# Decoder layer on eight cores: input terms of pair 3 and attention's scaling on TensorE, one convolution on GpSimd

## The chip, the cores and the metric

One Trainium2 chip, all 8 cores, each with its own half of one of four sequences. The metric is the device time of the slowest core in microseconds.

## The reference

Each row of 256 tokens passes a state-space layer, a cross attention and a quantized feed-forward layer, each followed by a normalization. Cut to what matters here:

```python
hs = silu(conv(x @ Win[:DI].T, Wconv) + bconv)          # depthwise, K = 4 taps
dt_in, B, C = split(hs @ Wx.T)                          # 128, 16, 16
dt = softplus(dt_in @ Wdt.T + bdt)
h = exp(A * dt) * h + (dt * B) * hs                     # scan over time, for each of 512 channels x 16 states
y = (sum over 16 states of h * C + hs * D) * silu(gate)
x = layernorm(x + y @ Wout.T)
attention = softmax(q @ k.T)                            # over the 256 rows of ctx
x = layernorm(x + x @ attention.T)
x = layernorm(x + bitlinear(silu(bitlinear(x, W1)), W2))  # weights to -1, 0, 1, inputs to 8 bits
```

## The kernel before, in words

A core holds 256 time steps (T): its own 128 tokens (M) and the 128 before them, from which only the state is wanted. Channels lie on the 128 partitions, so the 512 channels are four chunks. The 16 states are taken in 8 pairs. A step of the main loop is one pair of one chunk: 32 steps, step = chunk x 8 + pair. All engines walk the same slots s = 0 to 35, each with a list of side tasks at given slots (`PE_AT`, `ACT_AT`, `DVE_AT`, `POOL_AT`); the order within an engine is written out by hand and waits are on semaphores.

In a step, ScalarE makes the two decays exp(A dt) (L721). TensorE makes the input terms u times B: `uT` against a diagonal matrix of B, into one of four PSUM banks in turn (L457). VectorE scans both states at once over 512 elements (L1024). GpSimd multiplies the last 128 times of both states by C (`hc`, L874). TensorE adds the two products into the chunk's `y` bank, four slots later (`LAG_Y`, L477). At a chunk's end VectorE multiplies `y` by the gate (`z`, L1032), TensorE transposes it (L505), ScalarE copies it (L727) and TensorE multiplies it by Wout (L514).

For pairs 3 and 7 (`POOL_PAIRS`, from step 7 on: steps 7, 11, 15, 19, 23, 27 and 31) GpSimd makes the terms itself, `ub` = u times B rows that a DMA has spread over the partitions (L862), three slots ahead (`POOL_LEAD`), and the scan reads them from SBUF.

The head: SyncE's queue loads the inputs in order (L277 to L289), `w1` last of the first lot. TensorE projects chunks 0, 3, 1, 2 (L324). For chunks 0, 1, 2 ScalarE applies the last tap (L633) and VectorE the three earlier ones (L925), chunks 1 and 2 interleaved (L1116). For chunk 3 ScalarE copies the projection (`raw3`, L643) and TensorE applies the four taps with diagonal matrices made by GpSimd (L341, L823); ScalarE takes silu from its bank (L649). Then TensorE makes `xdt` and `bc` of the four chunks (L354, L363; `ORDER` = 0, 3, 1, 2), VectorE copies `xdt` (L945), TensorE makes `dt` in three parts (L400), ScalarE softplus (L660), VectorE `u` = dt hs (L985). B is transposed (L372), and VectorE makes the diagonals of pairs 0 and 1 (L967), GpSimd those of pairs 2 to 6 (L835). C and B rows go to DRAM and come back spread over the partitions (L292 to L301). ScalarE loads another table before and behind each use of softplus (L763, L765, L768, L771). VectorE sums |w1| in four pieces at slots 1 to 4 (L979).

The attention: exp with its sum at ScalarE's slot 17 (L673), 1/sum on VectorE at 16 (L999), `ex` scaled by it on GpSimd at 16 (L843), four transposes on TensorE at 21 (L422), a copy to `G` (L679), and the identity added to `G` on GpSimd at 22 (L849), so that one product with `G` gives x + x attention (L493, L431).

The end: after step 31's scan VectorE makes the last `hc` (L1045). TensorE's queue has, in this order, y of step 29, `acc_vG` (L493), y of 30, `acc_v` (L499), y of 31. Gating, a transpose and a copy of chunk 3 follow, then one product of 512 columns that completes both halves of the bank `acc` (L523), and VectorE's statistics of both halves (L1051, L1052). Fourteen filler products keep TensorE running (L486). The quantized layer comes after.

## Time and profile before

| | us |
|---|---|
| three timed runs, median (lowest to highest) | 90.17 (90.09 to 90.75) |
| the profiled execution | 90.94 |
| its span, slowest core (core 7) | 89.1 |
| spans of the eight cores | 86.5 to 89.1 |
| mean granted TensorE clock of the cores | 0.981 to 1.000 |

PE is TensorE, PEld its weight load, DVE VectorE, ACT ScalarE, POOL GpSimd, SP SyncE. Times are counted from the span's start. A float32 matrix product is two records in the profile, a transpose of this kernel one. A busy time is the sum of an engine's instructions; the chain goes back from the last instruction, at each step to what released it. All rows are of core 7.

### The profile page before, as it was taken

To read this page: it belongs to the slowest core of one execution; us is meant where nothing else is said; L and a number is where in the kernel's file an instruction comes from. 1 tells how busy PE (TensorE), PEld (TensorE's weight loads), DVE (VectorE), ACT (ScalarE), POOL (GpSimd) and SP (SyncE) were. 2 spreads that over 40 slices of the span, in tenths; PEclk is the share of its full clock that TensorE was granted. 3 is DMA by queue.
4 is the path that set the end of the run, shared out by engine and by line. 5 is a ranking of instruction groups with operands and counts; after the bars stand their busy time and mean duration, and the time that the engine had idled before them with its cause. 6 is when DMAs were issued, how large, how long until landed. Compare 5 with 4: busy or idle time off the path is not lost.

```text
span 89.1 us, 1141 instructions; the slowest of 8 cores (86.5 to 89.1 us)
## 1 busy us (share of the span) xinstructions
PE 69.6 (78%) x335; PEld 48.3 (54%) x335; DVE 64.3 (72%) x111; ACT 60.0 (67%) x126; POOL 47.9 (54%) x69
## 2 busy tenths in 40 slices
PE   4269999998999757929998778898794969598700
PEld 4156885466658435828886458665591824143400
DVE  1015256177999999999999999997999118829460
ACT  4063346699999693999989999999881057063200
POOL 2018300003999396863869999999999402201020
...
GB/s 15 242 140 292 302 294 220 4 4 3 85 305 334 265 389 100 7 0 0 0 0 0 4 0 7 0 0 0 0 0 0 0 0 0 0 0 0 0 0 59
DMA packets 3213, 6.84 MB, mean 77 GB/s; under 512 B 500, under 2 KB 1928, under 8 KB 2952
## 3 DMA queue, kind: packets, MB, share of 16 engines
...
q10 hardware_dynamic: 144, 0.13, 0.5%
q8 instruction: 2, 0.03, 0.2%
...
## 4 chain that ended last, share of the span: by engine, by line
PE 25%; POOL 19%; issue 18%; ACT 15%; DVE 14%; DMA 5%; POOLq 1%; DVEq 0%; ACTq 0%
POOL hc L874 15%; ACT decay L721 7%; PE bank L324 7%; DVE h L1024 5%; DMA win<-in_win 5%; PE bank L457 3%; PE bank L354 2%; PE bank L477 2%; POOL ub L862 2%; PE bank L341 2%; ACT L771 1%; ACT L768 1%; ACT L765 1%; ACT dt L660 1%; PE bank L363 1%
## 5 line engine op out<-in xcount | busy, mean ns | idle before, releaser
L874 POOL TENSOR_TENSOR hc<-h,Cb 128x256 f32<-128x256 f32 x31 | 27.1, 893 | 4.7 <-DVE h L1024 4.4
L1024 DVE TENSOR_TENSOR_SCAN h<-decay,bank 128x512 f32<-128x512 f32 x25 | 29.2, 1200 | 0.5 <-PE bank L457 0.5
L721 ACT ACTIVATE decay<-dt,negA 128x255 f32<-128x255 f32 x64 | 28.1, 499 | 0.0
L457 PE MATMUL bank<-diag_B,uT 128*128 128x256 f32 x100 | 25.8, 384 | 0.6 <-issue 0.3
L457 PEld LDWEIGHTS bank<-diag_B,uT 128*128 128x128 f32 x100 | 17.3, 190 | 3.7 <-DVE diag_B L967 0.7
L477 PE MATMUL bank<-ident,hc 128*128 128x128 f32 x64 | 12.6, 283 | 5.3 <-POOL hc L874 5.3
L477 PEld LDWEIGHTS bank<-ident,hc 128*128 128x128 f32 x64 | 7.7, 141 | 11.0 <-POOL hc L874 9.7
L835 POOL TENSOR_TENSOR diag_B<-ident,Bt 128x512 f32<-128x512 f32 x5 | 5.0, 1043 | 11.8 <-DVE diag_B L967 11.8
L1024 DVE TENSOR_TENSOR_SCAN h<-decay,ub 128x512 f32<-128x512 f32 x7 | 10.0, 1434 | 0.5 <-POOL ub L862 0.5
L862 POOL TENSOR_TENSOR ub<-u,Bb 128x512 f32<-128x512 f32 x7 | 8.9, 1278 | 1.5 <-DMA Bb<-b_rows 1.5
L324 PE MATMUL bank<-xT,win 128*128 128x256 f32 x16 | 6.6, 596 | 2.4 <-DMA win<-in_win 2.4
L324 PEld LDWEIGHTS bank<-xT,win 128*128 128x128 f32 x16 | 4.8, 313 | 4.1 <-DMA xT<-in_xT 2.7
L925 DVE SCALAR_TENSOR_TENSOR conv<-bank,vec,conv 128x255 f32<-128x255 f32 (+2 forms) x9 | 4.1, 479 | 3.6 <-ACT conv L633 3.3
L486 PE MATMUL bank<-w1q,identb 128*128 128x512 bf16 x27 | 6.2, 379 | 0.0
L727 ACT ACTIVATE zT<-bank 128x128 f32<-128x128 f32 x4 | 1.1, 278 | 5.1 <-PE bank L505 5.1
L486 PEld LDWEIGHTS bank<-w1q,identb 128*128 128x128 bf16 x27 | 2.6, 98 | 3.5 <-issue 0.6
L889 POOL TENSOR_TENSOR rstd<-vareps,mhalf 128x1 f32<-128x1 f32 x2 | 1.1, 554 | 5.3 <-DVE vareps L1107 5.3
L985 DVE TENSOR_TENSOR u<-dt,hs 128x256 f32<-128x256 f32 x4 | 2.6, 661 | 1.4 <-ACT dt L660 1.4
L919 DVE TENSOR_SCALAR negA<-negA 128x64 f32<-128x64 f32 x1 | 0.3, 292 | 4.5 <-ACT negA L753 4.5
L879 POOL TENSOR_TENSOR std<-vareps,phalf 128x1 f32<-128x1 f32 x1 | 0.6, 565 | 5.2 <-DVE vareps L1056 5.2
L633 ACT ACTIVATE conv<-bank,vec 128x256 f32<-128x256 f32 x3 | 1.7, 567 | 2.3 <-PE bank L324 2.3
L708 ACT ACTIVATE w1q<-w1f,nround 128x512 bf16<-128x512 f32 x4 | 2.9, 715 | 0.0
...
## 6 DMA issues: line engine op xcount, KB each, us to landing
w1f<-in_w SPq DMA_DIRECT2D x1, 1024.0 KB, 9.8
w2f<-in_w SPq DMA_DIRECT2D x1, 1024.0 KB, 12.0
...
```

The lines of the kernel that those rows point to most:

```text
L324: mm = nc.tensor.matmul(bank(name)[:, 0:T], win[:, c, k, :], xT[:, k, :], start=(k == 0), stop=(k == HK - 1))
L457: mm = nc.tensor.matmul(inputs(step).rearrange("p (j t) -> p j t", j=2)[:, :, half * M:(half + 1) * M], uT[:, c, half, :], diag_B[:, half, ...
L477: mm = nc.tensor.matmul(bank(f"y{c}")[:, 0:P], hc[:, step % HC_RING, j, :], ident[:, :], is_transpose=True, start=False, stop=(n + j == N ...
L486: nc.tensor.matmul(bank("y2"), identb[:, :], w1q[:, 0, 0:512], start=True, stop=True)
L708: nc.scalar.activation(out[:, piece(tile, i)], tile[:, piece(tile, i)], ACT.Sign, bias=nround[:, 0:1]).then_inc(done, 1)
L721: a = nc.scalar.activation(decay[:, step % DECAY_RING, j, 1:T], dt[:, c, 1:T], ACT.Exp, scale=negA[:, i:i + 1])
L835: nc.gpsimd.tensor_tensor(diag_B[:, :, n, :], ident[:, :].unsqueeze(1).unsqueeze(1).to_broadcast([P, 2, 2, P]), Bt[:, :, n].unsqueeze(3).t ...
L862: nc.gpsimd.tensor_tensor(ub[:, turn % 2, :, :], u[:, c, :].unsqueeze(1).to_broadcast([P, 2, T]), Bb[:, POOL_PAIRS.index(n // 2), :, :], A ...
L874: nc.gpsimd.tensor_tensor(hc[:, step % HC_RING, :, :], h[:, step % H_RING, :, M:T], Cb[:, n:n + 2, :], ALU.mult).then_inc(hc_ready, 1)
L925: return nc.vector.scalar_tensor_tensor(out=conv[:, c, j:T], in0=bank(f"proj{c}")[:, 0:T - j], scalar=vec[:, V_CONV + c * K + K - 1 - j:V_ ...
L985: nc.vector.tensor_tensor(u[:, c, :], dt[:, c, :], hs[:, c, :], ALU.mult).then_inc(u_ready[c], 1)
L1024: nc.vector.tensor_tensor_scan(h[:, step % H_RING, :, :].rearrange("p j t -> p (j t)"), decay[:, step % DECAY_RING, :, :].rearrange("p j t ...
```

## The change

- `POOL_PAIRS` is (7,): GpSimd makes the terms of steps 7, 15, 23 and 31 only; TensorE also those of 11, 19 and 27. B's rows that are spread by DMA halve.
- Chunk 3's convolution: ScalarE copies the projection and applies the last tap; GpSimd makes three scaled, shifted copies and adds them one by one. TensorE's four products and their diagonals go. VectorE does the taps of chunk 1, then of chunk 2.
- `ORDER` is (0, 1, 3, 2), `bc_input` follows each `dt_input`, `bc`'s transpose comes ahead of `dt_proj(1)`, and `dt_proj(2)` moves into slot 1 of the loop, behind the input terms.
- VectorE makes the diagonals of pair 0 only, and counts them by half; GpSimd makes those of pairs 1 to 6. The first two pieces of |w1| are summed ahead of the copy of `xdt`, and `w1` is loaded ahead of `wing`, `ctxT` and `wqk`.
- Attention: VectorE makes 1/sum and from it two diagonal matrices; TensorE multiplies `ex` by them in place of transposing and adds the identity by a product. GpSimd does neither any more.
- `acc` is two banks, each with its own 256 columns, completed one after the other with a semaphore count each; the statistics of one run once that one is complete. The filler goes to the bank of `q2T1` and waits for the last scan. `w2`'s second sign moves from slot 32 to 31.

```diff
-POOL_PAIRS = (3, 7)
-POOL_STEPS = [step for step in range(POOL_PAIRS[0] + 1, STEPS) if step % PAIRS in POOL_PAIRS]
+POOL_PAIRS = (7,)
+POOL_STEPS = [step for step in range(STEPS) if step % PAIRS in POOL_PAIRS]
...
-    ["proj3", "conv3", "q2T1"],
+    ["proj3", "q2T1"],
     ["dt1", "y1", "y3"],
-    ["bc", "y0", "y2"],
-    ["dt0", "gate", "energy", "vT", "acc"],
+    ["bc", "y0", "y2", "acc0"],
+    ["dt0", "gate", "energy", "vT", "acc1"],
...
-ORDER = (0, 3, 1, 2)
+ORDER = (0, 1, 3, 2)
...
-DVE_AT = {"u": {5: 1, 6: 2, 7: 3}, "w1_abs": {1: 0, 2: 1, 3: 2, 4: 3}, ...
+          "sign": ({16: 0, 19: 1, 21: 2, 22: 3}, {30: 0, 31: 1})}
+DVE_AT = {"u": {5: 1, 6: 2, 7: 3}, "w1_abs": {2: 2, 4: 3}, ...
...
-POOL_AT = {"att": 16, "G": 22}
-LOW_PAIRS = 2
+LOW_PAIRS = 1
...
             load("wdt", wdt[:, :], wdt_d)
+            load("w1", w1f[:, :], w1_d)
             load("wing", wing[:, :, :], wing_d)
             load("ctxT", ctxT[:, :], ctxT_d)
             load("wqk", wqk[:, :, :], wqk_d)
-            load("w1", w1f[:, :], w1_d)
...
-                if ORDER[i] == DC - 1:
-                    wait_read(pe, "conv3")
-                else:
-                    pe.wait_ge(hs_ready, TAPS.index(ORDER[i]) + 1)
+                pe.wait_ge(hs_ready, i + 1)
...
             def att_transpose():
-                pe.wait_ge(att_ready, 1)
+                pe.wait_ge(diag_srec_ready, 1)
                 wait_free(pe, "attT")
                 for t in range(HK):
                     for n in range(HK):
                         at = n * H + t * P
-                        mm = nc.tensor.transpose(bank("attT")[:, at:at + P], ex[:, t, n * P:(n + 1) * P], ident[:, :])
+                        if n == t:
+                            nc.tensor.matmul(bank("attT")[:, at:at + P], ident[:, :], ident[:, :], start=True, stop=False,
+                                             skip_group_check=True)
+                        mm = nc.tensor.matmul(bank("attT")[:, at:at + P], ex[:, t, n * P:(n + 1) * P], diag_srec[:, t, :],
+                                              start=(n != t), stop=True, skip_group_check=True)
                 mm.then_inc(full("attT"), 1)
 
             def wout_G():
 
-                pe.wait_ge(G_ready, 1)
+                wait_read(pe, "attT")
...
-                if step < LOW_PAIRS:
-                    pe.wait_ge(diag_low_ready, step + 1)
-                elif step < HIGH_PAIRS:
+                if LOW_PAIRS <= step < HIGH_PAIRS:
                     pe.wait_ge(diag_high_ready, step - LOW_PAIRS + 1)
...
-                    wait_read(pe, ("bcT", "uT0", "conv3", "xdt")[turn])
+                    wait_read(pe, ("bcT", "uT0", "proj3", "xdt")[turn])
                 for half in range(2):
+                    if step < LOW_PAIRS:
+                        pe.wait_ge(diag_low_ready, half + 1)
...
             def fill(task):
 
                 if task == "acc":
-                    wait_read(pe, "y2")
+                    pe.wait_ge(h_ready, STEPS)
                 for _ in range(FILL[task]):
-                    nc.tensor.matmul(bank("y2"), identb[:, :], w1q[:, 0, 0:512], start=True, stop=True)
+                    nc.tensor.matmul(bank("q2T1"), identb[:, :], w1q[:, 0, 0:512], start=True, stop=True)
...
-                nc.tensor.matmul(bank("acc"), zT[:, DC - 1, :], wout2[:, :, :].rearrange("p a h -> p (a h)"), start=False,
-                                 stop=True, skip_group_check=True).then_inc(full("acc"), 1)
+                for a in (1, 0):
+                    nc.tensor.matmul(bank(f"acc{a}")[:, 0:H], zT[:, DC - 1, :], wout2[:, a, :], start=False, stop=True,
+                                     skip_group_check=True).then_inc(acc_ready, 1)
...
-            conv3()
-            dt_input(0)
-            bc_input(0)
-            for i in range(1, DC):
+            for i in range(DC):
                 dt_input(i)
-            bc_input(1)
+                bc_input(i)
             dt_proj(0)
-            bc_input(2)
-            bc_input(3)
+            bc_transpose()
             dt_proj(1)
-            bc_transpose()
             u_transpose(0)
-            dt_proj(2)
             for s in SLOTS:
...
+                if s == PE_AT["dt"]:
+                    dt_proj(2)
...
-                wait_read(act, f"proj{c}")
+                if c == DC - 1:
+                    act.wait_ge(taps3_done, K - 1)
+                else:
+                    wait_read(act, f"proj{c}")
...
-            def read_raw3():
+            def read_proj3():
+
                 wait_full(act, "proj3")
-                nc.scalar.copy(raw3[:, :], bank("proj3")[:, 0:T]).then_inc(read("proj3"), 1)
-
-            def silu3():
-
-                wait_full(act, "conv3")
+                nc.scalar.copy(raw3[:, :], bank("proj3")[:, 0:T]).then_inc(raw3_ready, 1)
                 c = DC - 1
-                nc.scalar.activation(hs[:, c, :], bank("conv3")[:, 0:T], ACT.Silu,
-                                     bias=vec[:, V_BCONV + c:V_BCONV + c + 1]).then_inc(read("conv3"), 1)
+                nc.scalar.activation(conv[:, c, :], bank("proj3")[:, 0:T], ACT.Identity,
+                                     scale=vec[:, V_CONV + c * K + K - 1:V_CONV + c * K + K],
+                                     bias=vec[:, V_BCONV + c:V_BCONV + c + 1]).then_inc(read("proj3"), 1)
...
-            read_raw3()
+            read_proj3()
+            silu(0)
             first_tap(1)
             first_tap(2)
-            silu(0)
-            silu3()
             silu(1)
+            silu(3)
             silu(2)
...
+            def taps3():
+
+                pool.wait_ge(raw3_ready, 1)
+                for j in range(1, K):
+                    i = V_CONV + (DC - 1) * K + K - 1 - j
+                    a = nc.gpsimd.tensor_scalar(tap3[:, j - 1, j:T], raw3[:, 0:T - j], vec[:, i:i + 1], 1.0, ALU.mult,
+                                                ALU.mult)
+                link(a)
+                wait_read(pool, "proj3")
+                for j in range(1, K):
+                    nc.gpsimd.tensor_tensor(conv[:, DC - 1, j:T], conv[:, DC - 1, j:T], tap3[:, j - 1, j:T],
+                                            ALU.add).then_inc(taps3_done, 1)
+                    if j < K - 1:
+                        pool.wait_ge(taps3_done, j)
+
+            def skip_diagonals():
...
-            def normalize_att():
-                pool.wait_ge(srec_ready, 1)
-                for t in range(HK):
-                    a = nc.gpsimd.tensor_scalar(ex[:, t, :], ex[:, t, :], srec[:, t:t + 1], 1.0, ALU.mult, ALU.mult)
-                a.then_inc(att_ready, 1)
-
-            def add_identity():
-                wait_read(pool, "attT")
-                for n in range(HK):
-                    a = nc.gpsimd.tensor_tensor(G[:, n, n * P:(n + 1) * P], G[:, n, n * P:(n + 1) * P], ident[:, :],
-                                                ALU.add)
-                a.then_inc(G_ready, 1)
...
-            def B_diagonals(pair):
-                for n in range(2 * pair, 2 * pair + 2):
-                    for half in range(2):
-                        a = nc.vector.tensor_scalar(diag_B[:, half, n, :], ident[:, :], Bt[:, half, n:n + 1], None, ALU.mult)
+            def first_B_diagonals(half):
+                for n in range(2):
+                    a = nc.vector.tensor_scalar(diag_B[:, half, n, :], ident[:, :], Bt[:, half, n:n + 1], None, ALU.mult)
                 a.then_inc(diag_low_ready, 1)
...
-                nc.vector.reciprocal(srec[:, :], ssum[:, :]).then_inc(srec_ready, 1)
+                link(nc.vector.reciprocal(srec[:, :], ssum[:, :]))
+                for t in range(HK):
+                    a = nc.vector.tensor_scalar(diag_srec[:, t, :], ident[:, :], srec[:, t:t + 1], None, ALU.mult)
+                a.then_inc(diag_srec_ready, 1)
...
-                wait_full(dve, "acc")
-                both = bank("acc").rearrange("p (a h) -> p a h", a=2)
-                nc.vector.bn_stats(stats[:, 1, :], both[:, 1, :])
-                link(nc.vector.bn_stats(stats[:, 0, :], both[:, 0, :]))
+                dve.wait_ge(acc_ready, 1)
+                nc.vector.bn_stats(stats[:, 1, :], bank("acc1")[:, 0:H])
+                dve.wait_ge(acc_ready, 2)
+                link(nc.vector.bn_stats(stats[:, 0, :], bank("acc0")[:, 0:H]))
...
-            earlier_taps(1, 2)
+            earlier_taps(1)
+            earlier_taps(2)
+            abs_w1(0)
+            abs_w1(1)
             read_xdt()
-            dt_times_hs(0)
             read_bc()
             read_bcT()
-            B_diagonals(0)
+            dt_times_hs(0)
+            first_B_diagonals(0)
             read_uT0()
-            B_diagonals(1)
+            first_B_diagonals(1)
...
```

## Rows read from the trace of the kernel before

**Rows 1.** Page, part 1: busy us, share of the span, instructions.

```profile
PE 69.6 (78%) x335; PEld 48.3 (54%) x335; DVE 64.3 (72%) x111; ACT 60.0 (67%) x126; POOL 47.9 (54%) x69
```

**Rows 2.** Page, part 4: the chain's shares by engine and line.

```profile
POOL hc L874 15%; ACT decay L721 7%; PE bank L324 7%; DVE h L1024 5%; DMA win<-in_win 5%; PE bank L457 3%; PE bank L354 2%; PE bank L477 2%; POOL ub L862 2%; PE bank L341 2%; ACT L771 1%; ACT L768 1%; ACT L765 1%; ACT dt L660 1%; PE bank L363 1%
```

**Rows 3.** Windows 48.0 to 68.6 us: length, engines' busy us, clock, DMA.

```profile
48.00:68.60 20.60, 16.80 (x94) 12.33 (x92) 20.04 (x23) 18.34 (x41) 20.60 (x24) 1.00 0.01 1
```

**Rows 4.** The chain in order of time: start us, us, what (passes).

```profile
5.22 6.55 PE bank L324 x16
11.77 1.72 PE bank L341 x8
...
42.26 0.22 PE bank L477 x2
42.48 0.87 PE bank L457 x4
...
66.82 2.34 POOL hc L874 x2
...
71.43 0.30 DVE z L1032
...
73.70 0.43 DVE stats L1051
74.13 0.34 DVE stats L1052
```

**Rows 5.** VectorE in time, 61 to 69.5: start, busy, what [idle before].

```profile
61.26 0.29 DVE L1032 TENSOR_TENSOR z<-bank,g 128x128 f32<-128x128 f32 x1
62.01 1.73 DVE L1024 TENSOR_TENSOR_SCAN h<-decay,ub 128x512 f32<-128x512 f32 x1 [0.46 <-POOL ub L862]
...
67.31 1.33 DVE L1024 TENSOR_TENSOR_SCAN h<-decay,ub 128x512 f32<-128x512 f32 x1
68.67 0.76 DVE L1045 TENSOR_TENSOR hc<-h,Cb 128x256 f32<-128x256 f32 x1
```

**Rows 6.** GpSimd in order of time, 62.7 to 64.1 us.

```profile
62.61 1.66 POOL L874 TENSOR_TENSOR hc<-h,Cb 128x256 f32<-128x256 f32 x1
```

**Rows 7.** Line L874: ns minimum/median/maximum, first and last start.

```profile
L874 POOL TENSOR_TENSOR hc<-h,Cb x31: 723/732/1656, 26.6 to 69.1; 128x256 f32<-128x256 f32 x31
```

**Rows 8.** Groups by line and form: busy us, mean ns, idle before.

```profile
L1024 DVE TENSOR_TENSOR_SCAN h<-decay,bank 128x512 f32<-128x512 f32 x25 | 29.2, 1200 | 0.5 <-PE bank L457 0.5
...
L862 POOL TENSOR_TENSOR ub<-u,Bb 128x512 f32<-128x512 f32 x7 | 8.9, 1278 | 1.5 <-DMA Bb<-b_rows 1.5
...
L835 POOL TENSOR_TENSOR diag_B<-ident,Bt 128x512 f32<-128x512 f32 x5 | 5.0, 1043 | 11.8 <-DVE diag_B L967 11.8
...
L979 DVE TENSOR_REDUCE wsum<-w1f 128x1 f32<-128x512 f32 x4 | 2.6, 660 | 0.0
```

**Rows 9.** VectorE in order of time, 9 to 22.5 us.

```profile
12.41 2.44 DVE L925 SCALAR_TENSOR_TENSOR conv<-bank,vec,conv 128x255 f32<-128x255 f32 x5 [0.53 <-ACT conv L633]
16.13 0.42 DVE L945 COPY dtin<-bank 128x256 f32<-128x256 f32 x1 [1.28 <-PE bank L354]
...
20.63 0.86 DVE L967 TENSOR_SCALAR diag_B<-ident,Bt 128x128 f32<-128x128 f32 x4
21.95 1.22 DVE L1024 TENSOR_TENSOR_SCAN h<-decay,bank 128x512 f32<-128x512 f32 x1 [0.46 <-PE bank L457]
```

**Rows 10.** ScalarE in order of time, 9 to 66 us.

```profile
14.49 0.80 ACT L639 ACTIVATE hs<-conv 128x256 f32<-128x256 f32 x2 [0.49 <-DVE conv L925]
...
26.34 2.50 ACT L721 ACTIVATE decay<-dt,negA 128x255 f32<-128x255 f32 x6
...
64.89 0.90 ACT L721 ACTIVATE decay<-dt,negA 128x255 f32<-128x255 f32 x2
```

**Rows 11.** DMA issues: KB each, us from issue to landing.

```profile
w1f<-in_w SPq DMA_DIRECT2D x1, 1024.0 KB, 9.8
```

**Rows 12.** Line L985: ns minimum/median/maximum, first and last start.

```profile
L985 DVE TENSOR_TENSOR u<-dt,hs x4: 397/464/1320, 17.9 to 33.7; 128x256 f32<-128x256 f32 x4
```

More of the change, by code:

```diff
@@ L83 @@
 SLOTS = range(0, STEPS + LAG_Y)
-PE_AT = {"vG": STEPS + 1, "v": STEPS + 2, "gate": 3, "uT": {6: 1, 8: 2}, "qk": 9, "wsum1": 10, "energy": 11, "zT": {15: 0, 24: 1, 28: 2},
+PE_AT = {"vG": STEPS + 1, "v": STEPS + 2, "dt": 1, "gate": 3, "uT": {6: 1, 8: 2}, "qk": 9, "wsum1": 10, "energy": 11, "zT": {15: 0, 24: 1, 28: 2},
          "wsum2": 17, "add_z": {20: 0, 26: 1, 30: 2}, "attT": 21, "wg": 31}
@@ L145, in decoder_layer @@
         raw3 = sb("raw3", [P, T])
+        tap3 = sb("tap3", [P, K - 1, T])
         bc = sb("bc", [BC_ROWS, T])
@@ L162, in decoder_layer @@
         srec = sb("srec", [P, HK])
+        diag_srec = sb("diag_srec", [P, HK, P])
         G = sb("G", [P, HK, H])
@@ L334, in gate @@
                 mm.then_inc(full("gate"), 1)
-            def conv3():
-                pe.wait_ge(const_ready, 1)
-                wait_read(pe, "proj3")
-                for j in range(K):
-                    mm = nc.tensor.matmul(bank("conv3")[:, j:T], diag_conv[:, K - 1 - j, :], raw3[:, 0:T - j],
-                                          start=(j == 0), stop=(j == K - 1))
-                mm.then_inc(full("conv3"), 1)
             def dt_input(i):
@@ L819, in constants @@
                                         ALU.mult, ALU.mult).then_inc(mask_ready, 1)
+            def taps3():
[12 more added lines that the diff above has]
+            def skip_diagonals():
                 pool.wait_ge(ld["ident"], 16)
-                for k in range(K):
-                    i = V_CONV + (DC - 1) * K + k
-                    a = nc.gpsimd.tensor_scalar(diag_conv[:, k, :], ident[:, :], vec[:, i:i + 1], 1.0, ALU.mult, ALU.mult)
-                a.then_inc(const_ready, 1)
                 for c in range(DC):
@@ L891, in _ @@
             constants()
+            taps3()
+            skip_diagonals()
             B_diagonals()
@@ L1056, in second_norm @@
                 nc.vector.tensor_tensor(vareps[:, 0:1], mv[:, 1, 1:2], eps2[:, :], ALU.add).then_inc(var_ready, 1)
-                link(nc.vector.tensor_scalar(xc[:, :], both[:, 1, :], mv[:, 1, 0:1], None, ALU.subtract))
+                link(nc.vector.tensor_scalar(xc[:, :], bank("acc1")[:, 0:H], mv[:, 1, 0:1], None, ALU.subtract))
                 link(nc.vector.tensor_reduce(amax[:, :], xc[:, :], AX.X, ALU.max, apply_absolute_value=True))
```

24 lines of the change are left out of this document (10 added, 14 removed).

## The prediction

> **What bounds the kernel now.** I read the page's busy shares first, then the chain that ended last, then the windows of the recurrence, and only then single engines in order of time. The shares name no bound: TensorE stands highest with 78% and GpSimd lowest with 54% [rows 1]. The chain does: GpSimd's products `hc` (L874) hold 15% of the span, more than any other line [rows 2]. Between 48.0 and 68.6 us GpSimd is busy for 20.60 of 20.60 us, VectorE for 20.04, ScalarE for 18.34, TensorE for 16.80 [rows 3]. So in the second half of the scan GpSimd is full, VectorE nearly so, and TensorE has 3.8 us to spare. What GpSimd does too late is seen at the end: the last scan starts at 67.31 and has ended by 68.67, but GpSimd's `hc` of the last two of its steps runs until 69.16, and behind it stand 2.2 us of TensorE work in one queue (L477, L493, L477, L499, L477) before VectorE can gate chunk 3 at about 71.4 [rows 4, 5].
>
> Why is GpSimd full? An `hc` takes 732 ns at the median, but one started during a scan that reads `ub` took 1.66 us [rows 6, 7]: two engines want SBUF operands together, and one stands still until the other is through. The opposite order is there too: the scan of step 27 was 0.46 us late for `ub` and took 1.73 us against 1.20 for the mean scan that takes its terms from a bank [rows 5, 8]. Each GpSimd pair so costs GpSimd 1.28 us of product and about 0.9 us of standing still, and VectorE 0 to 1.1 us.
>
> The profiled execution took 90.94 us, its span 89.1; the median of the three timed runs is 90.17, so a saving is taken from the profile's times and the forecast is that saving off 90.17.
>
> **The head, up to the first scan (21.95 us now).** TensorE's convolution of chunk 3 (8 passes, 1.72 us [rows 4]) goes. Its replacement on GpSimd: it can start when ScalarE has copied `proj3` at 9.4. Three scaled copies of 128x255 at about 0.46 (estimate between the 128x256 and smaller forms of GpSimd) and three chained additions at `hc`'s 0.73 and some 0.05 of waiting end at 13.2. The bounds: additions at half (12.1) and all six at the 1.28 of an `ub` product (17.4). ScalarE wants it after silu(1) at about 13.3, so it is hidden in my value and would cost 3 us at the dear bound. VectorE's taps of chunks 1 and 2, now one after the other, take 6 x 0.49 from 11.40 and have no 0.5 us hole in the middle (12.41 plus 2.44 ends at 14.85 now [rows 9]): 14.45. silu(2) then ends at 14.9 in place of 15.3 [rows 10]. `xdt` is full 0.8 later, 15.7, and VectorE reads it not at 16.13 [rows 9] but at 15.75. In front of that read now stand two sums of `w1`, 0.66 each at 0.57 spacing [rows 8]: 14.45 to 15.7, just inside the hole. They need `w1`, which lands 9.8 us after an issue at 6.6, so at 16.4 [rows 11]; moved ahead of 768 KB of other loads it should be 2.5 us earlier (1792 KB came in the 5.5 us after `wdt`, 326 KB per us), 13.9 to 14.5. There is no slack: each us later is a us on the path. I take 0; the bounds are 0 and +1.5.
>
> From here the path shortens by its order: `bc_input(2)`, `bc_input(3)` and `dt_proj(1)` no longer stand ahead of the transposes of `bc` and `u0`, and only one pair's diagonals are made before the first terms, split so that half 0 starts on the first two. My times: dt0 full 17.0, softplus to 17.5, `u0` 18.0, two diagonals 18.4, transposes 18.5, copy 18.9, last two diagonals 19.3 (four take 0.86 [rows 9]), terms done 20.0. The first scan starts at 20.05 in place of 21.95 [rows 9]: **1.9 us saved.** Pair 1's diagonals now come from GpSimd (first of six, 1.04 each [rows 8]), at 20.4, so the second scan waits 0.25 us for them; it costs nothing later, see next.
>
> **Scans 1 to 7.** Two sums of `w1` fewer would save 1.15 more, but ScalarE does not follow: decays 0 to 3, then a table load, three softplus, a table load, and the pair of step 4 starts at 26.34 [rows 10]. All that moves only by the 0.35 us by which dt0 is earlier, to 26.0, so scan 4 starts at 26.9 in place of 28.8. Saved so far stays 1.9. `dt_proj(2)`, moved behind the second terms, is 0.87 us of TensorE (4 passes) at 21.3 to 22.1 and is ready before ScalarE asks at 23.4. GpSimd's own diagonals end at 25.4 in place of 26.6, the `C` rows (stored 2 us earlier) are there. Up to scan 8 I give 0.2 for luck with the products `u`, one of which took 1320 ns beside GpSimd [rows 12] against 397 for the least: 2.1.
>
> **Scans 8 to 15.** Step 11's terms come from TensorE: GpSimd loses 2.2 us of load, the scan 0.2. A step is for TensorE 0.87 (4 passes of terms) and 0.22 (2 of `y`) [rows 4] against 1.11 between bank scans, so a full chunk is 7 x 0.87 + 8 x 0.22 + about 0.8 of skip, transpose and `add_z` = 8.6, against VectorE's 7 x 1.11 + 1.3 + 0.2 = 9.3. It keeps up, but around the query and key work it has 0.87 more to do before the transpose of z0, which ScalarE waits for: 0.9 us of ScalarE's lead go. Saved at scan 12: 2.25.
>
> **The attention part.** GpSimd loses 0.9 (scaling `ex`) and 0.9 (identity); TensorE does 12 passes for 4, 0.9 more, at slot 21, hidden by its slack. VectorE gets the path's share: a link after the reciprocal and two diagonals of 128x128, 2 x 0.22 + 0.1 by the spacing in [rows 9]. They are made as GpSimd's held-up `hc` runs; the bounds are no wait and one `hc` each (1.46), as `u` shows that such a wait exists [rows 12]. I take 0.4, since one `hc` is half through. Saved at scan 16: 2.25 - 0.55 - 0.4 = 1.3.
>
> **Scans 16 to 31.** From 47.97 to 67.31 are now 19.3 us for 15 scans. New: 14 x 1.115 + 1.33 (step 23 still from `ub`) + 0.55 for the mean of `w2` + 0.18 + 0.18 for two gatings + 0.33 for `vT` = 18.2. So 1.1 more; it is the late, stretched scan 27 [rows 5]. Saved at scan 31: 2.4. ScalarE's last decays end at 65.78 now [rows 10] and 1.3 to 1.8 earlier then, 64.0 to 64.5, against a scan 31 at 64.9: it is next in line, with half a us of air.
>
> **The end.** `hc` of step 30 starts as scan 30 ends, so scan 31 waits for it: it ends at 66.6 in place of 68.6, VectorE's last `hc` 0.76 later [rows 5] at 67.4, two passes of TensorE, z at 67.85 in place of 71.43. The 2.2 us queue behind GpSimd is worked off before. Saved: 3.6. Then the sum `acc` is finished in two halves, so the first statistics run beside the second half's passes; the 0.34 of L1052 [rows 4] goes: 3.95. The 15 us behind are unchanged. **90.17 - 3.95 = 86.2 us** (profiled: 87.0).
>
> The Trainium skill ("SBUF — State Buffer", section "Who interferes with whom") says that the port pair shared by VectorE and GpSimd is an exclusive lock which a VectorE instruction with two SBUF inputs takes, and a `tensor_scalar` in a two-port mode as well. The trace agrees on the first (1.66 against 0.73). By the second part each of the two new diagonals would wait for an `hc`; that makes the second rival below.
>
> **Rivals.**
> A, ScalarE sets the end. For it: it is busy 18.34 of 20.60 us [rows 3], its decays lead scan 31 by only 1.5 us, and it gains just 1.3 where it waits for z0's transpose. Against: its last decays land before the scan asks. If TensorE's extra terms cost it another 0.8 us there, scan 31 moves out by about as much: 87.0.
>
> B, the new diagonals stand still for two whole `hc`, 1.46 for 0.40: 87.3. Against: scan 16 to 31 has waits that may swallow part.
>
> C, the head misses: `w1` lands at 15.5 to 16, or GpSimd's convolution is at its dear bound. 1 to 1.5 us back: 87.2 to 87.7. For it: no slack in [rows 11].
>
> D, slower than before: TensorE's clock. At the start 16 passes of 256 columns took 6.55 us, 0.41 each; eight right after took 1.72, 0.215 each [rows 4]: half the rate, 1.2 for 2.4 GHz, though the granted clock reads 1.00 in both. Without the convolution, TensorE stands idle between 12.7 and 13.4 and in pieces up to 20.4. If the rate fell back there, a step would take 2.2 us and not 1.1 of TensorE, and each step so run costs 1.05; from four steps on nothing of the gain is left, and eight give 94.6. Against: in the kernel now it stands idle from 38.0 to 39.6 and goes on at 0.87 for four passes.
>
> E, the change doesn't do what it says: the tail lag stays since GpSimd, still with four `ub` and their collisions, is late again. Its load per chunk would be 8 x 0.70 + 1.25 + 0.9 = 7.75 for 9.3 us, so little speaks for it; only the head, scan 27 and the halves remain: 88.5.
>
> **The numbers.** Forecast 0.50, A 0.13, B 0.12, C 0.13, E 0.05, D 0.04; the other 0.03 is a larger gain (ScalarE's lead grows too), 85.0. The range 85.0 to 88.0 holds the forecast with its bounds, A, B and C. What a measurement here can tell from no change is about 1%, 0.9 us: faster 0.94 (all but D and half of a bad mix of C with E), same 0.03, slower 0.03.
>
> **What would show it.** First scan at 20.0 to 20.1 and scan 4 at 26.9 right behind its decays; `w1`'s sums without a hole ahead of `dtin`; three adds on GpSimd ended by 13.3; `hc` within 0.2 us of its scan's end in most steps, with some 0.9 us of idle per chunk on GpSimd; diagonals of `srec` at 0.28 each (B: 0.7 and more); gating of chunk 3 some 4.3 us after scan 30's start and not 5.5. Wrong would be: TensorE's passes at 0.43, GpSimd still 20 of 20 us busy, or scans waiting for L721.

## The result and the profile after

The changed kernel took 87.71 us at the median of four runs (87.56 to 89.11) against 90.22 (90.09 to 90.75) of the kernel before beside it: ratio 0.9705, 95% interval 0.9652 to 0.9758. That is some 2.6 us saved, where 3.95 were forecast; 86.2 us were forecast, and 87.7 lies near the upper end of the range. Medians here are of all runs of a kernel, ratios of the fast runs alone: in a slow one the cores of a die run over 1% longer at a lower clock. The profiled execution took 87.84 us with a span of 86.0; all rows of after are of core 2.

Busy shares of the page, to be read against [rows 1]:

```profile
PE 69.0 (80%) x348; PEld 50.1 (58%) x349; DVE 64.0 (74%) x109; ACT 60.2 (70%) x127; POOL 43.0 (50%) x65
```

The window of the recurrence, to be read against [rows 3] (stretch, its length, busy us of PE, PEld, DVE, ACT and POOL, granted clock, DMA share, GB/s):

```profile
48.00:66.00 18.00, 17.54 (x109) 14.94 (x107) 17.90 (x22) 17.97 (x41) 13.43 (x18) 1.00 0.01 1
```

GpSimd was busy for all of its time and is now for 13.4 of 18.0 us. No engine took its place alone: ScalarE, VectorE and TensorE are each within 3% of full. The groups by line show the same [rows 8]:

```profile
L1016 DVE TENSOR_TENSOR_SCAN h<-decay,bank 128x512 f32<-128x512 f32 x28 | 32.6, 1203 | 2.0 <-PE bank L450 1.9
...
L866 POOL TENSOR_TENSOR hc<-h,Cb 128x256 f32<-128x256 f32 x31 | 24.3, 795 | 11.5 <-DVE h L1016 11.5
```

GpSimd now stands idle for 11.5 us ahead of its products `hc`, waiting for scans. The end, VectorE in order of time:

```profile
66.11 1.66 DVE L1016 TENSOR_TENSOR_SCAN h<-decay,ub 128x512 f32<-128x512 f32 x1
67.80 0.42 DVE L1037 TENSOR_TENSOR hc<-h,Cb 128x256 f32<-128x256 f32 x1
68.76 0.29 DVE L1024 TENSOR_TENSOR z<-bank,g 128x128 f32<-128x128 f32 x1 [0.53 <-PE bank L470]
70.60 0.43 DVE L1042 BATCH_NORM_STATS2 stats<-bank 128x6 f32<-128x256 f32 x1 [1.55 <-PE bank L518]
71.03 0.43 DVE L1044 BATCH_NORM_STATS2 stats<-bank 128x6 f32<-128x256 f32 x1
```

Chunk 3 is gated 0.96 us after VectorE's `hc` starts; before, the same distance was 2.8 us [rows 4, 5].

**Where the time went, by stages.** The first product of the head starts 4.0 to 5.5 us into the span, by core and run, which blurs a per cent of the total. From there on stages can be compared. The table gives the time between starts, worked out from the traces, as the mean of the eight cores of one profiled execution; "end" is from the gating of chunk 3 to the copy of the output.

| kernel | first product to scan 0 | 0 to 8 | 8 to 12 | 12 to 16 | 16 to 31 | 31 to z | end | sum |
|---|---|---|---|---|---|---|---|---|
| before | 16.25 | 14.15 | 7.06 | 4.52 | 19.33 | 4.13 | 15.08 | 80.52 |
| after | 15.58 | 14.63 | 6.91 | 5.76 | 17.97 | 2.65 | 14.75 | 78.26 |
| forecast change | -1.9 | -0.2 | -0.15 | +0.95 | -1.1 | -1.2 | -0.35 | -3.95 |
| measured change | -0.67 | +0.48 | -0.15 | +1.24 | -1.36 | -1.48 | -0.33 | -2.26 |
| a0, as after | 15.63 | 14.42 | 6.91 | 5.76 | 17.97 | 2.65 | 14.75 | 78.10 |
| a1, sums late | 15.41 | 14.35 | 6.91 | 5.76 | 17.97 | 2.65 | 14.76 | 77.81 |
| a7, order | 15.14 | 14.50 | 6.91 | 5.76 | 17.97 | 2.65 | 14.75 | 77.69 |
| a12, conv on PE | 16.20 | 14.63 | 6.91 | 5.76 | 17.97 | 2.65 | 14.76 | 78.89 |
| a8, ub waits | 16.31 | 14.10 | 6.91 | 5.76 | 17.97 | 2.65 | 14.75 | 78.45 |
| b1, before with pairs | 16.24 | 13.99 | 6.91 | 4.68 | 18.22 | 2.65 | 15.08 | 77.76 |
| a2, pairs 3 and 7 | 15.65 | 14.09 | 7.05 | 5.76 | 18.51 | 3.05 | 14.75 | 78.84 |
| a3, attention back | 15.96 | 14.51 | 6.91 | 4.68 | 18.22 | 2.65 | 14.75 | 77.69 |
| a5, diagonals ACT | 16.10 | 14.37 | 6.91 | 4.68 | 18.80 | 2.65 | 14.75 | 78.27 |
| a10, four edits | 14.96 | 13.91 | 6.91 | 4.69 | 18.23 | 2.65 | 14.76 | 76.11 |
| a11, zT0 later | 14.98 | 13.91 | 6.91 | 4.52 | 17.97 | 2.65 | 14.75 | 75.70 |

Columns from scan 8 on repeat to 0.02 us between kernels with the same code there; the first one does not. Six kernels with the head of after (after, a0, a2, a3, a5, a8) have 15.58 to 16.31 there, mean 15.87. Most of that spread can be taken apart. The first product to the end of the last silu, where loads are still landing, differs by about a us between cores. Behind the last silu the parts of the head repeat, with two exceptions that the next table shows (us, worked out from the traces, mean of the cores, range over cores in brackets where it is more than 0.03):

| head | last silu to `xdt` full | `xdt` full to its copy `dtin` | `dtin` to scan 0 | sum |
|---|---|---|---|---|
| before, b1 | 0.80 | 0.04 | 5.83 | 6.67 |
| forecast | 0.8 | 0.05 | 4.30 | 5.15 |
| after | 1.71 | 0.26 (0.04 to 1.07) | 4.45 | 6.42 |
| a0, a2, a3, a5, a8 | 1.69 to 1.71 (1.53 to 1.72) | 0.26 to 0.59 (0.04 to 1.57) | 4.45, in eight cores 5.12 to 5.65 | 6.60 to 7.03 |
| a1 | 1.71 | 0.04 | 4.46 | 6.21 |
| a7, a10, a11 | 0.95 | 0.04 | 4.80 | 5.79 |
| a12 | 2.59 (2.49 to 2.80) | 0.07 (0.04 to 0.30) | 4.46 | 7.12 |

The first exception is the wait for `w1` ahead of `dtin`. The second is TensorE's clock, seen in 8 of the 40 cores of a0, a2, a3, a5 and a8: it fell to half rate behind that wait. The slowest core of a5, TensorE in order of time, then the window of its first terms:

```profile
16.85 0.67 PE L390 MATMUL bank<-dtin,wdt 128*128 128x256 f32 x2 [1.56 <-DVE dtin L944]
19.82 3.78 PE L451 MATMUL bank<-diag_B,uT 128*128 128x256 f32 x8 [0.52 <-DVE uT L987]
```

```profile
19.80:23.00 3.20, 3.18 (x8) 2.50 (x9) 1.42 (x3) 3.18 (x9) 2.76 (x3) 0.50 0.75 154
```

The granted clock is 0.50 there (1.2 GHz for 2.4), the passes follow each other by 0.427 us for 0.216, and scan 0 comes 5.65 us behind `dtin` for 4.45. In each of the eight cores TensorE had stood idle for 0.25 to 1.56 us ahead of the products of `dtin`, while VectorE's sums waited for `w1`; other cores stood idle there for up to 1.35 us and kept the clock, so the traces give no more than that. The mean granted clocks of all runs point the same way: 0.973 or less in 21 of 192 cores of the six kernels with this head, in 16 of their 24 runs, and in none of 160 cores of a1, a7, a10, a11 and a12. The slowest core, which sets the time, was such a core in three of four runs of a2, a5 and a8 each and in one of a0, so these medians carry the cost.

All three shortfalls stand in the trace of after, the smallest first. Between scans 15 and 16, VectorE in order of time:

```profile
45.72 1.20 DVE L1016 TENSOR_TENSOR_SCAN h<-decay,ub 128x512 f32<-128x512 f32 x1
46.94 0.17 DVE L988 RECIPROCAL srec<-ssum 128x2 f32<-128x2 f32 x1
47.14 1.07 DVE L990 TENSOR_SCALAR diag_srec<-ident,srec 128x128 f32<-128x128 f32 x2
48.14 1.21 DVE L1016 TENSOR_TENSOR_SCAN h<-decay,bank 128x512 f32<-128x512 f32 x1
```

and GpSimd beside it:

```profile
45.88 2.25 POOL L866 TENSOR_TENSOR hc<-h,Cb 128x256 f32<-128x256 f32 x2 [0.38 <-DVE h L1016]
```

The scan from `ub` at 45.72 stretches the first `hc` to 1.56 us, so `hc` runs without a break until 48.13, and each of the two diagonals ends 0.08 us behind an `hc`. They take 0.38 and 0.77 us, 1.07 together, where the two of L956 take 0.48: a wait of 0.6 us, with 0.4 forecast and 1.46 in rival B. The Trainium skill ("SBUF — State Buffer", section "Who interferes with whom") says that a `tensor_scalar` can enter a two-port mode, in which it and GpSimd shut each other out of the shared ports for a whole instruction; the trace agrees by these two numbers. The same meeting of engines hits a product `u` in the stage from scan 4 to 8, GpSimd and VectorE in order of time:

```profile
28.83 1.28 POOL L854 TENSOR_TENSOR ub<-u,Bb 128x512 f32<-128x512 f32 x1
```

```profile
28.88 1.51 DVE L974 TENSOR_TENSOR u<-dt,hs 128x256 f32<-128x256 f32 x1
30.32 1.21 DVE L1016 TENSOR_TENSOR_SCAN h<-decay,bank 128x512 f32<-128x512 f32 x1
```

`u` started 0.05 us behind `ub` and took 1.51 us for its usual 0.4; the scan behind it paid. The largest shortfall, the head, is in the chain in order of time (start, us, what):

```profile
4.94 10.23 DMA w1f<-in_w
15.16 0.02 issue
15.19 0.76 DVE wsum L968 x2
15.95 0.44 issue
16.39 0.42 DVE dtin L935
```

The two sums wait for `w1`, which lands at 15.17, and VectorE reads `xdt` at 16.39 only (forecast: 15.75). Behind that stands a second cause, TensorE in order of time:

```profile
12.79 0.70 PE L343 MATMUL bank<-hs,wx 128*128 128x256 f32 x2 [0.80 <-ACT hs L633]
13.42 0.63 PE L352 MATMUL bank<-hs,wbc 128*48 128x256 f32 x2
13.98 0.70 PE L343 MATMUL bank<-hs,wx 128*128 128x256 f32 x2
14.61 0.63 PE L352 MATMUL bank<-hs,wbc 128*48 128x256 f32 x2
15.17 0.70 PE L343 MATMUL bank<-hs,wx 128*128 128x256 f32 x2
```

`dt_input` and `bc_input` in turn, 4 passes, repeat every 1.19 us, where four passes of terms take 0.87 [rows 4]. ScalarE was through with the last chunk's silu at 14.17, and `xdt` was full at about 15.87: 1.7 us later, where the forecast had 0.8, since the last `dt_input` stands behind the `bc_input` of the chunks before it.

GpSimd's convolution ended at 12.72 (forecast 13.2) and was hidden:

```profile
8.91 1.41 POOL L818 TENSOR_SCALAR tap<-raw,vec 128x255 f32<-128x255 f32 x3 [3.28 <-ACT raw L638]
10.40 2.32 POOL L823 TENSOR_TENSOR conv<-conv,tap 128x255 f32<-128x255 f32 x3
```

### The profile page after: what moved, and what is told of

It is laid out like the page before. It is cut to its first block, busy times and chain, and to the rows that moved or that the text cites. A ratio compares the mean times of both kernels' runs of the same rounds, so it can differ in the third digit from the quotient of the medians.

```text
span 86.0 us, 1158 instructions; the slowest of 8 cores (84.5 to 86.0 us)
## 1 busy us (share of the span) xinstructions
PE 69.0 (80%) x348; PEld 50.1 (58%) x349; DVE 64.0 (74%) x109; ACT 60.2 (70%) x127; POOL 43.0 (50%) x65
## 4 chain that ended last, share of the span: by engine, by line
PE 23%; issue 22%; POOL 16%; DVE 14%; DMA 12%; ACT 5%; SPq 4%; POOLq 1%; ACTq 0%
POOL hc L866 12%; DMA w1f<-in_w 12%; PE bank L450 10%; SPq L276 4%; DVE h L1016 4%; PE bank L470 3%; POOL ub L854 2%; PE bank L333 2%; PE bank L389 2%; DVE u L974 2%; ACT L757 1%; POOL diag_B L840 1%; ACT decay L713 1%; PE bank L508 1%; PE bank L424 1%
## 5 line engine op out<-in xcount | busy, mean ns | idle before, releaser
L1016 DVE TENSOR_TENSOR_SCAN h<-decay,bank 128x512 f32<-128x512 f32 x28 | 32.6, 1203 | 2.0 <-PE bank L450 1.9
L866 POOL TENSOR_TENSOR hc<-h,Cb 128x256 f32<-128x256 f32 x31 | 24.3, 795 | 11.5 <-DVE h L1016 11.5
L450 PE MATMUL bank<-diag_B,uT 128*128 128x256 f32 x112 | 29.1, 384 | 1.1 <-DVE uT L978 0.5
L450 PEld LDWEIGHTS bank<-diag_B,uT 128*128 128x128 f32 x112 | 19.4, 190 | 4.2 <-POOL diag_B L840 1.0
L325 PE MATMUL bank<-xT,win 128*128 128x256 f32 x16 | 5.4, 495 | 2.8 <-DMA win<-in_win 2.8
L1016 DVE TENSOR_TENSOR_SCAN h<-decay,ub 128x512 f32<-128x512 f32 x4 | 5.8, 1450 | 0.0
L854 POOL TENSOR_TENSOR ub<-u,Bb 128x512 f32<-128x512 f32 x4 | 5.1, 1278 | 0.0
L968 DVE TENSOR_REDUCE wsum<-w1f 128x1 f32<-128x512 f32 x4 | 2.6, 670 | 1.5 <-DMA w1f<-in_w 1.5
L343 PE MATMUL bank<-hs,wx 128*128 128x256 f32 x8 | 2.7, 418 | 0.8 <-ACT hs L633 0.8
L652 ACT ACTIVATE dt<-bank,vec 128x256 f32<-128x256 f32 x4 | 1.7, 471 | 2.2 <-PE bank L389 2.2
## 6 DMA issues: line engine op xcount, KB each, us to landing
w1f<-in_w SPq DMA_DIRECT2D x1, 1024.0 KB, 10.2
```

Of the source, the lines that this page charges most:

```text
L325: mm = nc.tensor.matmul(bank(name)[:, 0:T], win[:, c, k, :], xT[:, k, :], start=(k == 0), stop=(k == HK - 1))
L343: mm = nc.tensor.matmul(bank("xdt")[:, 0:T], wx[:, ORDER[i], :], hs[:, ORDER[i], :], start=(i == 0), stop=(i == DC - 1))
L450: mm = nc.tensor.matmul(inputs(step).rearrange("p (j t) -> p j t", j=2)[:, :, half * M:(half + 1) * M], uT[:, c, half, :], diag_B[:, half, ...
L854: nc.gpsimd.tensor_tensor(ub[:, turn % 2, :, :], u[:, c, :].unsqueeze(1).to_broadcast([P, 2, T]), Bb[:, POOL_PAIRS.index(n // 2), :, :], A ...
L866: nc.gpsimd.tensor_tensor(hc[:, step % HC_RING, :, :], h[:, step % H_RING, :, M:T], Cb[:, n:n + 2, :], ALU.mult).then_inc(hc_ready, 1)
L1016: nc.vector.tensor_tensor_scan(h[:, step % H_RING, :, :].rearrange("p j t -> p (j t)"), decay[:, step % DECAY_RING, :, :].rearrange("p j t ...
```

## The experiments

All of them compute the whole reference. Ratios are to the kernel before, run beside each.

**a0, the changed kernel once more.** No edit.

> The changed kernel once more, as the reference for the other kernels beside it. Every theory: 87.7 us, ratio 0.970 to the kernel before, within 0.3%.

88.46 us, ratio 0.9775 (0.9623 to 0.9927). The time is 0.8 us above the expected 87.7, but the interval holds 0.9705; in three of the four runs one core had a mean clock of 0.973 or less. The stages from scan 8 on are the same to 0.02 us.

**a1, the sums of `w1` back behind scans 0 to 3.**

```diff
-"w1_abs": {2: 2, 4: 3}
+"w1_abs": {1: 0, 2: 1, 3: 2, 4: 3}
...
             earlier_taps(2)
-            abs_w1(0)
-            abs_w1(1)
             read_xdt()
```

> Changed kernel, but all four sums of |w1| stand at slots 1 to 4 of the loop as before; the load order stays new. Theory 1 (the sums ahead of dtin wait for w1 and hold up the head): dtin begins right behind xdt, 0.5 to 0.8 us earlier counted from the first projection, the first scan as much, and the loop takes the two sums in VectorE's holes ahead of scans 1 and 4, so the total is 0.5 us lower, 87.2. Rival (the holes are needed: 2 x 0.57 come back in scans 1 to 4): the head is 0.5 earlier, scan 4 is not, total 87.7.

87.87 us, ratio 0.9739 (0.967 to 0.9807). First product to `dtin` 10.95 us at the mean against 11.02 to 11.56 in the kernels with the sums ahead. `dtin` follows the full `xdt` by 0.04 us in every core. So waiting for `w1` cost 0.2 to 0.55 us at the mean of a run and up to 1.5 us in a core, and with it went every fall of the clock. At the mean it is not most of what the head lacks. The expected 0.5 us off the total did not come against the kernel after (ratios 0.9739 and 0.9705); against a0, in the same set of runs, the median is 0.59 us lower, but the intervals of the ratios overlap.

**a7, a1 and another order of the head's products.** `xdt` is complete before `bc_input(2)` and `bc_input(3)`.

```diff
-            for i in range(DC):
+            for i in range(2):
                 dt_input(i)
                 bc_input(i)
+            dt_input(2)
+            dt_input(3)
+            bc_input(2)
+            bc_input(3)
             dt_proj(0)
```

> Changed kernel with the sums of |w1| in the loop and TensorE's products of the head as dt0 bc0 dt1 bc1 dt2 dt3 bc2 bc3. Theory 2 (xdt is late because each switch between the weights of 128 and of 48 columns costs 0.33 us and bc stands between the last two dt products): dtin begins 1.8 us behind the start of VectorE's last tap and not 2.7, and as dt_proj(0) then stands behind two bc products, the first scan gains only 0.2 to 0.3: total 87.3 to 87.5. Rival (xdt waits for silu of chunk 2 alone): dtin as in a1_sums_late, 2.7 behind the tap, total as there.

87.33 us, ratio 0.9657 (0.9591 to 0.9723). TensorE of core 6:

```profile
13.25 0.70 PE L343 MATMUL bank<-hs,wx 128*128 128x256 f32 x2 [0.65 <-ACT hs L637]
13.88 0.63 PE L352 MATMUL bank<-hs,wbc 128*48 128x256 f32 x2
14.44 1.13 PE L343 MATMUL bank<-hs,wx 128*128 128x256 f32 x4
15.51 1.06 PE L352 MATMUL bank<-hs,wbc 128*48 128x256 f32 x4
```

The copy of `xdt` starts 1.92 us after the last tap does (13.69 to 15.61), in a1 2.68, in every core. First product to `dtin` is 10.34 us, 0.61 less than in a1; 0.34 of it is given back up to scan 0, since `bc` comes later. With a10 and a11 three kernels have this head, at 14.96 to 15.14 us, all below the 15.58 to 16.31 of the head of after. By the parts behind the last silu the order is worth 0.76 us at `dtin` and 0.42 at scan 0 (6.21 to 5.79), and in the kernel after it is the larger part of what is wrong there.

**a12, chunk 3's convolution back on TensorE**, after the projections.

```diff
                 proj(c)
+            conv3()
             for i in range(DC):
...
-            taps3()
             skip_diagonals()
...
+                for k in range(K):
+                    i = V_CONV + (DC - 1) * K + k
+                    a = nc.gpsimd.tensor_scalar(diag_conv[:, k, :], ident[:, :], vec[:, i:i + 1], 1.0, ALU.mult, ALU.mult)
```

> Changed kernel, but TensorE convolves chunk 3 again with diagonals from GpSimd; the rest stays. Theory 2 (the head is TensorE's queue of dt and bc products, 1.19 us a pair): 1.72 us more stand in that queue and dtin is 1.0 to 1.3 later from the first projection, 88.8. Rival (they fit into the hole between the pair of chunk 0 and that of chunk 1, 0.8 us wide): 0.3 later or less, 87.9.

88.55 us, ratio 0.9769 (0.9731 to 0.9807). First product to `dtin` 11.74 us, above all six kernels with the head of after (11.02 to 11.56), but to scan 0 it is 16.20, inside their spread. TensorE of its slowest core:

```profile
11.17 1.88 PE L341 MATMUL bank<-raw,diag_conv 128*128 128x256 f32 x8
12.89 0.59 PE L354 MATMUL bank<-hs,wx 128*128 128x256 f32 x2
```

The eight passes stand ahead of `dt_input(0)`. `xdt` is full 2.59 us behind the last silu for 1.71, and the wait for `w1` is nearly hidden behind it, so scan 0 comes 0.70 us later than in after, counted from that silu (7.12 for 6.42). That is less than the 1.0 to 1.3 of the theory and more than the 0.3 of its rival.

**a8, GpSimd's first `ub` waits for `u1`.**

```diff
                 pool.wait_ge(u_ready[c], 1)
+                if turn == 0:
+                    pool.wait_ge(u_ready[1], 1)
```

> Changed kernel, but GpSimd's first ub (step 7) also waits for u1. Theory 3 (u1 took 1.5 us for 0.4 because ub had started 0.05 us before it, and GpSimd's wait is the cheaper one): u1 takes 0.4, scan 4 to 8 goes from 7.7 to 7.0 to 7.3 on the cores that lost the race. Rival (ub then collides with u2, or the scan of step 7 waits for it): 7.7 stays, in another place.

88.46 us, ratio 0.9694 (0.9608 to 0.9781). The products `u`, min/median/max in ns, in after and then in a8:

```profile
L974 DVE TENSOR_TENSOR u<-dt,hs x4: 391/409/1511, 18.2 to 32.9; 128x256 f32<-128x256 f32 x4
```

```profile
L976 DVE TENSOR_TENSOR u<-dt,hs x4: 399/467/673, 18.0 to 33.8; 128x256 f32<-128x256 f32 x4
```

The 1.51 us product is gone, and scan 4 to 8 takes 7.00 us in every core, where after had 7.72 and a0 7.49 (6.7 to 7.7) at the mean. The meeting of `ub` and `u1` costs 0.4 to 0.7 us. It shows in the stage and not in the ratio, as this run's head was the slowest of all (16.31): `w1` came late in it, and the clock fell in two of its cores.

**b1, the kernel before with the pair change alone.**

```diff
-POOL_PAIRS = (3, 7)
-POOL_STEPS = [step for step in range(POOL_PAIRS[0] + 1, STEPS) if step % PAIRS in POOL_PAIRS]
+POOL_PAIRS = (7,)
+POOL_STEPS = [step for step in range(STEPS) if step % PAIRS in POOL_PAIRS]
```

> Kernel before with POOL_PAIRS = (7,) alone. Theory 1 (pair 3 alone frees the second half): scan 16 to 31 falls from 19.3 to 18.2 or less, and scan 31 to the gate of chunk 3 from 4.1 to 2.7 to 3.2 us, so 2.0 to 2.5 us lower than before, nearly all of the measured gain. Rival (attention's 1.8 us on GpSimd and the moved orders are needed too): hc still trails by 1 us or more at the end and the gain is 1 us or less.

88.26 us, ratio 0.9736 (0.9662 to 0.9811), the sum of stages 77.76 us: 2.76 below before, and 0.5 below after. More than the 2.0 to 2.5 us expected: the pair change alone brings all of the gain. The rest of the change gives 0.66 in the head and 0.33 at the end, and takes 0.64 up to scan 8 and 1.08 at the diagonals, for 0.25 back in scans 16 to 31.

**a2, after with pairs 3 and 7 on GpSimd again.**

```diff
-POOL_PAIRS = (7,)
-POOL_STEPS = [step for step in range(STEPS) if step % PAIRS in POOL_PAIRS]
+POOL_PAIRS = (3, 7)
+POOL_STEPS = [step for step in range(4, STEPS) if step % PAIRS in POOL_PAIRS]
```

> Changed kernel, but GpSimd makes the terms of pair 3 as well (steps 7, 11, 15 ... 31). Theory 1 (taking pair 3 off GpSimd is what frees the second half): GpSimd is full again from step 16, hc falls 1 to 2 us behind its scans, scan 27 waits, and the gate of chunk 3 comes 1.0 to 1.5 us later: 88.9. Rival (with attention's work gone GpSimd has room for the three products, and TensorE is relieved of 2.6 us): within 0.3 us of 87.7. A second rival has 87.2, if TensorE's full queue is what sets the pace.

90.01 us, ratio 0.9896 (0.9713 to 1.0079). Scan 8 to 12 +0.14, 16 to 31 +0.54, 31 to z +0.40: 1.1 us, less than the 2.7 that the same pairs are worth in the kernel before (b1). The medians are 2.3 us apart; the stages do not show the rest, and each of the four runs had a core at a mean clock of 0.968 or less. That the pairs cost less here is probably since the attention part is no longer on GpSimd, which was not tried by itself; GpSimd is not full:

```profile
48.00:66.00 18.00, 16.01 (x97) 13.06 (x98) 17.90 (x22) 17.41 (x40) 16.60 (x18) 1.00 0.00 1
```

**a3, attention's 1/sum and identity back on GpSimd.**

```diff
             def att_transpose():
-                pe.wait_ge(diag_srec_ready, 1)
+                pe.wait_ge(att_ready, 1)
...
+                        mm = nc.tensor.transpose(bank("attT")[:, at:at + P], ex[:, t, n * P:(n + 1) * P], ident[:, :])
...
-                link(nc.vector.reciprocal(srec[:, :], ssum[:, :]))
-                for t in range(HK):
-                    a = nc.vector.tensor_scalar(diag_srec[:, t, :], ident[:, :], srec[:, t:t + 1], None, ALU.mult)
-                a.then_inc(diag_srec_ready, 1)
+                nc.vector.reciprocal(srec[:, :], ssum[:, :]).then_inc(srec_ready, 1)
```

> Changed kernel, but attention's scaling and identity are back on GpSimd, with plain transposes. Theory 1 (the two diagonals and their link cost VectorE's path 1.2 us, most of it waiting for a running hc, and GpSimd has 11.5 us of idle time that would have hidden its own 1.8 us): scan 16 begins 0.2 behind scan 15's end and not 1.2, total 0.7 to 1.0 us lower, 86.9. Rival (GpSimd's two pieces make hc late in steps 16 to 24 and TensorE's y with it, as before): total 87.7 or above.

87.72 us, ratio 0.9736 (0.9649 to 0.9823). Scan 12 to 16 takes 1.08 less and 16 to 31 takes 0.25 more: 0.83 in favour of GpSimd. The expected 86.9 did not come, as this run's head was 0.38 slower than after's and the total hides the stage. What sets the pace then is the forecast's rival A, seen in the window and in the chain's shares between 46 and 66 us:

```profile
48.00:66.00 18.00, 17.80 (x106) 14.86 (x104) 17.78 (x22) 18.00 (x41) 15.93 (x23) 1.00 0.01 1
```

```profile
by line: ACT decay L710 59.5%; ACT w2f L688 12.3%; ACT w1q L697 9.2%; DVE h L1027 8.4%; ACT w1f L688 6.1%; ACT ex L662 4.6%; ACT w2q L697 3.1%; ACT G L668 2.3%; ACT zT L716 1.6%; issue 0.9%; DVE vT L1040 0.5%; DVEq L1026 0.2%
```

**a5, the two diagonals on ScalarE at slot 19.**

```diff
+            def srec_diagonals():
+                act.wait_ge(srec_ready, 1)
+                for t in range(HK):
+                    a = nc.scalar.activation(diag_srec[:, t, :], ident[:, :], ACT.Copy, scale=srec[:, t:t + 1])
+                a.then_inc(diag_srec_ready, 1)
```

> Changed kernel, but ScalarE makes the two diagonals of 1/sum (slot 19), where no port is shared; TensorE's products stay. Theory 1 (the 1.2 us between scan 15 and 16 is mostly the diagonals waiting for a running hc): scan 12 to 16 takes 4.7 in place of 5.76, scan 16 to 31 at most 0.3 more, total 0.8 to 1.0 lower. Rival (ScalarE is next in line, 1.0 us ahead of the scans at the end, and gets 0.5 us of work): scans from 28 on wait for decays and half of it comes back, 0.4 to 0.5 lower.

88.8 us, ratio 0.9833 (0.9757 to 0.9908). Scan 12 to 16 falls by the same 1.08, but 16 to 31 grows by 0.83, to 18.80 us, so nearly all is given back; I had expected it kept. The chain from 46 us on shows neither diagonals nor decays but TensorE:

```profile
53.28 0.22 PE bank L413 x2
53.50 0.67 PE bank L415 x6
54.17 0.22 PE bank L413 x2
54.39 0.22 PE bank L415 x2
```

These 12 passes of the new attention product, on the path. Against a3 with its four, the stage is 0.58 longer. In after they are not seen, which I put down to the diagonals: they have held VectorE up just before. By that the two costs of that part, about 1.1 us of VectorE and 0.6 to 0.8 of TensorE (18.80 us for 18.22 and 17.97), are not added but cover each other, and removing one alone brings little.

**a10, the edits of a1, a7, a3 and a8 together.**

```diff
+POOL_AT = {"att": 16, "G": 22}
...
-            for i in range(DC):
+            for i in range(2):
                 dt_input(i)
                 bc_input(i)
+            dt_input(2)
...
+                if turn == 0:
+                    pool.wait_ge(u_ready[1], 1)
```

> Changed kernel with four edits together: attention's scaling on GpSimd, sums of |w1| in the loop, the head's products as dt0 bc0 dt1 bc1 dt2 dt3 bc2 bc3, and the first ub behind u1. By the stages measured one by one, from the first projection to the last instruction of VectorE: 10.35 + 4.8 + 6.9 + 7.0 + 6.9 + 4.7 + 18.2 + 2.65 + 1.85 + 12.9 = 76.3 us against 78.2, total 85.8 to 86.0. Rival (ScalarE, full from step 17 on, does not move by more than 0.6 us, so the rest of the gain ends as waits for decays): 86.5 to 87.

86.35 us, ratio 0.949 (0.9405 to 0.9574); stages 76.11, 2.15 below after and near the 76.3 expected: the gains of the stages add up. The time is between the 85.8 to 86.0 of the theory and the 86.5 of its rival.

**a11, a10 and ScalarE's copy of z0's transpose one slot later.** ScalarE stood idle ahead of that copy in after too:

```profile
44.93 0.28 ACT L719 ACTIVATE zT<-bank 128x128 f32<-128x128 f32 x1 [1.22 <-PE bank L499]
```

```diff
-"zT": {16: 0, 25: 1, 29: 2}
+"zT": {17: 0, 25: 1, 29: 2}
```

> a10_four_edits, but ScalarE copies the transpose of z0 at slot 17 and not 16. Theory 5 (with attention on GpSimd ScalarE sets the pace from step 17 to 31, and starts that stretch late because it stands 1.2 us before this copy): the stall goes and scan 16 to 31 falls from 18.2 to 17.4 or a little less, total 0.6 to 0.8 us under a10_four_edits. Rival (TensorE, busy 19.80 of 20.00 us there, is as full, and sets the pace at once): no more than 0.3.

85.91 us (85.62 to 85.97), ratio 0.9479 (0.9445 to 0.9512): the best kernel of the study, ahead of before and, by ratios whose intervals are apart, of after. Scan 12 to 16 -0.17, 16 to 31 -0.26: 0.4 us, between the 0.6 to 0.8 expected and the 0.3 of the rival. Now TensorE is full, and ScalarE too; the chain between 44 and 65 us, which in a10 went through ScalarE's decays (57%), goes through TensorE:

```profile
45.00:62.00 17.00, 17.00 (x105) 14.68 (x104) 16.90 (x21) 17.00 (x40) 15.34 (x20) 1.00 0.01 1
```

```profile
by line: PE bank L447 58.2%; PE bank L467 19.1%; DVE h L1033 7.5%; PE bank L505 6.4%; PE bank L421 4.1%; PE bank L457 2.1%; PE bank L412 2.1%; DVE vT L1046 1.9%; PE bank L496 1.0%; PE bank L429 0.6%
```

## Why the prediction was right, and where it was not

- The bound was read rightly: GpSimd in the scan's second half, and the lag it leaves at the end. Scans 16 to 31, the last gating and the two halves of `acc` gave 3.17 us, with 2.65 forecast; b1 shows that `POOL_PAIRS` alone does it, a2 that the line counts in the changed kernel too. Undone alone, the halves were not tried; the first statistics come 1.84 us after the gating for 2.27, and 0.10 of it is lost behind.
- The head failed, 0.67 us for 1.9. The step that failed is "`xdt` is full 0.8 later": it priced `dt_input` after the last silu and left out `bc_input`, which the change puts between, and which costs 1.19 us a pair with it. Measured is 1.71, in every core of after, and that is 0.91 of the 1.23 us missing. Rival C's late `w1` is true beside it (15.17 for 13.9 to 14.5), with 0.22 us at the mean of after and up to 0.55 in the other kernels with this head; its other half, GpSimd's convolution at the dear bound, is not (12.72). From `dtin` to scan 0 the new order gave 1.38 of the 1.52 forecast. The estimate "should be 2.5 us earlier" took one core's rate of transfer; the load took 10.2 us from an earlier issue. That `w1`'s place in the queue matters by itself wasn't tried.
- "0.2 for luck with the products `u`" was +0.4 of loss up to scan 8: an engine moved in time meets another, and `ub` met `u1` by 0.05 us. Waiting 0.1 us for the terms of scan 4 is the rest.
- The diagonals were nearly right: 0.55 for themselves and the link plus 0.4 of wait forecast, 1.08 by a3. The other 0.16 of scans 12 to 16 is in b1 too (4.68 for 4.52), and a11 takes it back by the later copy of z0's transpose; the forecast had it as ScalarE's lead and gave it no price. The wait was longer than 0.4 since `hc` ran on without a break for two, since a scan from `ub` had stretched the first, and that scan stands just ahead of the slot in the schedule.
- Three engines near full, and not one, bound the scan now. ScalarE (a3, b1) or TensorE (a5, a11) takes over as soon as some other wait goes, which rival A had as a danger at z0's transpose, and a11 shows it there with 0.4 us.
- Rival D did not come in the profiled run of after, where passes of 256 columns keep their spacing of 0.22 us, but it is real: in 8 of 48 cores of the kernels with this head the clock fell to 0.50 just where D had it, in the head, for 0.66 to 1.20 us up to scan 0. All eight had waited for `w1`, which D did not name, and the clock was back after the first steps, where D's 94.6 took eight steps. The kernel before has it once as well, in core 5 from 34.6 to 37.5 us (granted 0.52). E did not come.
- That 87.7 lies in the range owes something to its width of 3 us. The misses are 1.23 in the head, 0.68 up to scan 8 and 0.29 up to 16, and 0.54 more than forecast came back behind. (6 x 0.49 from 11.40 is 14.34 and not 14.45; nothing hangs on it.)
